# Attention output projection in three F32R passes, first-layer rows kept in DRAM, and squares summed by ScalarE

**Profiler page.** How to read it: one execution, slowest core, us unless ns; L and a number is a source line. 1 busy time by engine, 2 the same in 40 slices (tenths; PEclk the granted TensorE clock), 3 DMA queues, 4 the chain that set the end, 5 groups by cost and what they waited for, 6 DMA issues and landing times. The chain is left out here.

```text
span 927.0 us, 18156 instructions
## 1 busy us (share of the span) xinstructions
PE 852.9 (92%) x5811; PEld 714.1 (77%) x5818; DVE 686.5 (74%) x1582; ACT 459.3 (50%) x1007; POOL 598.9 (65%) x777
## 2 busy tenths in 40 slices
PE   2989999999999999999999999997899888899980
PEld 1767888888888888888888888886776667799970
DVE  5769788798888887887988888874475667555546
ACT  0625554555545554545555455454344655366643
POOL 3068787877877878878778788783071377244432
PEclk9999999999999999999999999999999998999996
DMA  9850202012022021020220220602620012244453
GB/s 318 284 168 8 57 7 64 15 47 63 0 63 57 6 63 46 17 63 2 61 63 0 63 57 6 148 17 79 166 91 1 24 52 75 81 117 126 121 176 136
DMA packets 56942, 69.63 MB, mean 75 GB/s; under 512 B 5686, under 2 KB 51430, under 8 KB 56006
## 3 DMA queue, kind: packets, MB, share of 16 engines
q1 hardware_dynamic: 50054, 58.23, 22.4%
q0 software_dynamic: 3472, 9.35, 2.7%
q10 hardware_dynamic: 3376, 1.54, 0.6%
HBM read 37.61 MB, written 31.50 MB: 75 GB/s over the span
## 5 line engine op out<-in xcount | busy, mean ns | idle before, releaser
L630 PE MATMUL psum<-w_split,x_parts 128*128 128x512 f32 x1152 | 297.3, 403 | 2.4 <-PEq L197 2.4
L630 PEld LDWEIGHTS psum<-w_split,x_parts 128*128 128x128 f32 x1152 | 209.5, 190 | 40.9 <-issue 2.5
L888 POOL TENSOR_TENSOR arena<-arena,rot_s 128x256 f32<-128x256 f32 x128 | 157.7, 1252 | 68.8 <-issue 35.8
L764 ACT ACTIVATE arena<-arena 128x1024 f32<-128x1024 f32 x64 | 68.0, 1063 | 126.4 <-DVE arena L848 126.4
L899 POOL TENSOR_TENSOR stats<-stats 128x8 f32<-128x8 f32 x64 | 123.1, 1924 | 5.0
L903 POOL TENSOR_TENSOR arena<-arena,stats 128x1024 f32<-128x1024 f32 x64 | 122.2, 1910 | 5.0
L661 PE MATMUL psum<-wo,arena 128*128 128x256 f32 x512 | 122.3, 382 | 1.4 <-ACT arena L759 1.4
L744 ACT ACTIVATE arena<-psum 64x128 f32<-64x128 f32 x256 | 69.2, 270 | 69.6 <-PE psum L678 67.2
L661 PEld LDWEIGHTS psum<-wo,arena 128*128 128x128 f32 x512 | 93.1, 192 | 12.0 <-ACT arena L759 1.8
L853 DVE TENSOR_TENSOR arena<-arena,rot_c 128x1024 f32<-128x1024 f32 x64 | 78.4, 1226 | 8.4
L791 DVE TENSOR_REDUCE stats<-arena 128x8 f32<-128x1024 f32 x64 | 77.6, 1213 | 0.0
(11 more groups left out here) (271 smaller groups left out, 1685.2 us busy)
## 6 DMA issues: line engine op xcount, KB each, us to landing
routed_rows<-wds_raw SPq DMA_DIRECT2D x17, 1032.0 KB, 7.3
arena<-routed_rows SPq DMA_DIRECT2D x39, 129.0 KB
arena<-y_rows SPq DMA_DIRECT2D x8, 512.0 KB, 4.6
x<-in_x SPq DMA_DIRECT2D x1, 2048.0 KB, 9.1
wo<-in_Wo SPq DMA_DIRECT2D x1, 2048.0 KB, 16.1
arena<-in_Wq SPq DMA_DIRECT2D x1, 2048.0 KB, 20.7
arena<-in_Wlk SPq DMA_DIRECT2D x1, 2048.0 KB, 17.3
arena<-in_Wlv SPq DMA_DIRECT2D x1, 2048.0 KB, 7.5
```

The source lines that it names most:

```text
L630: last = nc.tensor.matmul(bank[:, :], xs[:, k, :], w_split[:, i, part, k, g * GW:(g + 1) * GW], start=n == 0, stop=n == 5)
L764: nc.scalar.activation(squares, qk_b, ACT.Square).then_inc(squared, 1)
L888: last = nc.gpsimd.tensor_tensor(halves(part[:, i]), halves(src[:, i, :, 0:ROT])[:, :, ::-1, :], mem["rot_s"][:, i, :].rearrange("p (a b) ...
```

**Starting point.**

| what | value |
|---|---|
| time, median of 3 | 928.78 us |
| the profiled execution's own time | 928.95 us |
| span of the profile | 927.0 us |
| granted TensorE clock, mean | 0.979 |
| busy PE / PEld / DVE / ACT / POOL | 852.9 / 714.1 / 686.5 / 459.3 / 598.9 us |
| DMA, mean over the span | 75 GB/s |
| stretch 110 to 400 us: busy PE / DVE / ACT / POOL | 287.14 / 246.08 / 152.25 / 233.80 us of 290 |

**Computes.**

```python
q = apply_rope(rmsnorm(heads(x @ Wq + bq), qn_w), pos)
lk = apply_rope(rmsnorm(heads(x @ Wlk + blk), kn_w), pos)
lv = heads(x @ Wlv + blv)
...
merged = 0.5 * (ctx_c + ctx_l)          # compressed and local attention
out = merged.transpose(0, 2, 1, 3).reshape(B, S, NH * HD) @ Wo + bo
...
x = _layernorm(x + attention)            # x1, read again by the next two sublayers
x = _layernorm(x + mixing(x, ctx_2048))
x = _layernorm(x + feed_forward(x))      # 8 experts, 2 per token, and a shared one
```

**Modification.** Three things change. The output projection becomes three F32R matmuls for each head (high by high, high by low, low by high): ScalarE writes the high part of the context, VectorE now subtracts it to get the low part, and `wo` is split once, in the first tile's steps. To make room, x1 rows go to DRAM tile by tile and come back in four loads at the start of mixing, where `wh` and `wg` are now loaded as well. ScalarE squares the eight heads of a step one by one, the queries' four ahead of the keys', each with an accumulator output that replaces VectorE's sum; TensorE turns keys before queries, and ScalarE copies them in that order.

```diff
@@ -125,8 +121,7 @@
         }
         routed_rows = nc.dram_tensor("routed_rows", (ROWS, XD), F32, kind="Internal").ap()
         y_rows = nc.dram_tensor("y_rows", (2 * TOK + ROWS, D), F32, kind="Internal").ap()
-        mem["x1"] = mem["x1_row"][:, :, 0:D]
-        mem["x1_flat"] = mem["x1_row"][:, :, :].rearrange("p t d -> p (t d)")[:, 0:TILES * D]
+        mem["x1_rows"] = nc.dram_tensor("x1_rows", (TILES, P, D), F32, kind="Internal").ap()
         psum = ctx.enter_context(nc.psum_tensor("psum", [P, 8 * 512], F32))
         banks = [psum[:, i * 512:(i + 1) * 512] for i in range(8)]
...
         with nc.sbuf_tensor("qk_bias", [P, 2, NH * HD], F32) as qk_bias:
             mem["qk_bias"] = qk_bias
-            prologue(nc, a, scratch, mem, banks)
-            attention(nc, a, scratch, mem, banks)
+            with nc.sbuf_tensor("wo_raw", [P, NH, D], F32, side="right") as wo, \
+                    nc.sbuf_tensor("x_block", [P, TILES * D], F32, side="right") as x_block:
+                mem["wo"], mem["x1_flat"] = wo, x_block[:, :]
+                prologue(nc, a, scratch, mem, banks)
+            with nc.sbuf_tensor("wo_parts", [P, 2, NH, D], F32R, side="right") as wo_parts, \
+                    nc.sbuf_tensor("ctx_parts", [P, 2, GW], F32R, side="right") as ctx_parts:
+                mem["wo_parts"], mem["ctx_parts"] = wo_parts, ctx_parts
+                attention(nc, a, scratch, mem, banks)
+            for name, shape in (("wo", [P, NH, D]), ("x1_row", [P, TILES, XD]), ("wh", [P, RH, HD]), ("wg", [P, KD, D])):
+                mem[name] = ctx.enter_context(nc.sbuf_tensor(name, shape, F32, side="right"))
+            mem["x1"] = mem["x1_row"][:, :, 0:D]
             mixing(nc, a, mem, psum)
...
@@ -247,6 +251,9 @@
             sp.wait_ge(cw_by_act, NH // 8)
             sp.wait_ge(cw_by_dve, NH // 8)
             store_cw(sp, scratch, mem, 0)
+            sp.wait_ge(cw_by_act, 5)
+            sp.wait_ge(cw_by_dve, 3)
+            store_cw(sp, scratch, mem, 1)
         @block.scalar
         def _(act):
...
@@ -591,6 +598,12 @@
                 wait(sp, o_ready, t)
                 sp.dma_start(cw_t, at(cwr, t)).then_inc(cw_loaded, 16)
+            def keep(t):
+
+                wait(sp, x1_ready, t)
+                dst = mem["x1_rows"][t - 1] if isinstance(t, int) else mem["x1_rows"][bass.ds(t - 1, 1)][0]
+                sp.dma_start(dst, h_sb).then_inc(x1_stored, 16)
+
             rows_of = mem["routed_rows"].rearrange("(t p r) d -> t p r d", p=P, r=8)
             nothing = mem["wds_raw"][:, :, :].rearrange("p i d -> p (i d)")[:, 0:XD].unsqueeze(1).to_broadcast([P, 8, XD])
...
@@ -607,10 +619,12 @@
             with sp.Fori(1, TILES - 1) as t:
                 tokens(t + 1)
                 rest(t)
+                keep(t)
                 clear(t)
             for t in range(TILES - 1, ROWS // (8 * P)):
                 clear(t)
             rest(TILES - 1)
+            keep(TILES - 1)
             sp.dma_start(first_ctx(mem), a["ctxT"].rearrange("(h p) n -> p h n", p=P)[:, :, 0:P]).then_inc(mem["ctx_loaded"], 16)
...
@@ -641,25 +656,28 @@
                     if has(s0, g, 2):
                         wait(pe, normed, s - 1)
-                        wait(pe, ctx_copied, s - 3)
                         wait(pe, kT_copied, s - 2)
                         src = rot[g % 2]
-                        for j in range(G):
-                            last = nc.tensor.transpose(bank_t0[:, j * P:(j + 1) * P], src[:, j * HD:(j + 1) * HD], ident[:, :])
-                        last.then_inc(q_turned, 1)
                         for j in range(G):
                             last = nc.tensor.transpose(bank_t1[:, j * P:(j + 1) * P],
                                                        src[:, GW + j * HD:GW + (j + 1) * HD], ident[:, :])
                         last.then_inc(k_turned, 1)
+                        wait(pe, ctx_split, s - 3)
+                        for j in range(G):
+                            last = nc.tensor.transpose(bank_t0[:, j * P:(j + 1) * P], src[:, j * HD:(j + 1) * HD], ident[:, :])
+                        last.then_inc(q_turned, 1)
                     if has(s0, g, 4):
-                        wait(pe, ctx_copied, s - 3)
+                        wait(pe, ctx_split, s - 3)
+                        if isinstance(t, int) and t == 1:
+                            pe.wait_ge(wo_split, g + 1)
                         if g == 0:
                             wait(pe, h_summed, t - 1)
                         for j in range(G):
-                            nc.tensor.matmul(bank_o[:, 0:D], ctxT[:, j * P:(j + 1) * P], wo[:, g * G + j, :],
-                                             start=g == 0 and j == 0, stop=False)
+                            for m, (c, w) in enumerate(((ctx_hi, wo_hi), (ctx_hi, wo_lo), (ctx_lo, wo_hi))):
+                                nc.tensor.matmul(bank_o[:, 0:D], c[:, j * P:(j + 1) * P], w[:, g * G + j, :],
+                                                 start=g == 0 and j == 0 and m == 0, stop=False)
                         if g == ST - 1:
                             wait(pe, pcT_copied, t)
...
@@ -722,13 +740,13 @@
                     s = s0 + g
                     if has(s0, g, 2):
-                        wait(act, q_turned, s - 1)
+                        wait(act, k_turned, s - 1)
                         wait(act, scored, s - 2)
-                        nc.scalar.activation(qT, bank_t0[:, :], ACT.Copy).then_inc(qT_copied, 1)
-                        wait(act, k_turned, s - 1)
                         nc.scalar.activation(kT[(g + 2) % ST][:, :, :, 0:S],
                                              bank_t1[:, :].rearrange("p (h b k) -> p h b k", h=G, b=2),
                                              ACT.Copy).then_inc(kT_copied, 1)
+                        wait(act, q_turned, s - 1)
+                        nc.scalar.activation(qT, bank_t0[:, :], ACT.Copy).then_inc(qT_copied, 1)
                     if has(s0, g, 3):
                         wait(act, p_turned, s - 2)
@@ -756,14 +774,24 @@
                         nc.scalar.activation(e_sb, shifted, ACT.Exp, scale=SCALE).then_inc(exped, 1)
                     if has(s0, g, 3):
                         wait(act, ctx_ready, s - 2)
-                        nc.scalar.activation(ctxT, bank_t0[:, :], ACT.Copy, scale=0.5).then_inc(ctx_copied, 1)
+                        nc.scalar.activation(ctx_hi, bank_t0[:, :], ACT.Copy, scale=0.5).then_inc(ctx_copied, 1)
                     if has(s0, g, 0):
                         wait(act, q_biased, s + 1)
-                        wait(act, k_biased, s + 1)
-                        wait(act, summed_sq, s)
-                        nc.scalar.activation(squares, qk_b, ACT.Square).then_inc(squared, 1)
+                        wait(act, ms_ready, s)
+                        for h in range(2 * G):
+                            if h == G:
+                                wait(act, k_biased, s + 1)
+                            last = nc.scalar.activation(squares[:, h * HD:(h + 1) * HD], qk_b[:, h * HD:(h + 1) * HD], ACT.Square,
+                                                        accum_out=ss[:, h:h + 1])
+                        last.then_inc(summed_sq, 1)
                         wait(act, v_proj, s + 1)
                         nc.scalar.activation(v_sb[g], bank_v[:, :], ACT.Copy).then_inc(v_copied, 1)
+                        if isinstance(t, int) and t == 0:
+
+                            if g == 0:
+                                act.wait_ge(mem["cw_stored"], 16 * 2 * NC)
+                            nc.scalar.activation(wo_hi[:, g * G:(g + 1) * G, :], wo[:, g * G:(g + 1) * G, :],
+                                                 ACT.Copy).then_inc(wo_high, 1)
             tiles(act, tile)
...
@@ -786,9 +814,6 @@
                         split(t)
                     if has(s0, g, 1):
-                        wait(dve, squared, s)
-                        wait(dve, ms_ready, s - 1)
-                        nc.vector.tensor_reduce(ss, heads(squares, 2 * G), AX_X, ALU.add).then_inc(summed_sq, 1)
...
@@ -798,6 +823,7 @@
                         wait(dve, o_ready, t)
                         wait(dve, res_loaded, t * 16)
+                        wait(dve, x1_stored, (t - 1) * 16)
                         nc.vector.tensor_tensor(h_sb, bank_o[:, 0:D], x_res, ALU.add).then_inc(h_summed, 1)
                         wait(dve, h_summed, t)
...
@@ -819,7 +845,7 @@
                         if isinstance(t, int) and t == 0 and g < 2:
                             dve.wait_ge(bias_loaded[g], 32 if g == 0 else 32 * (ST - 1))
-                        wait(dve, squared, s)
+                        wait(dve, summed_sq, s)
                         wait(dve, sin_part, s)
                         wait(dve, q_proj, s + 1)
                         nc.vector.tensor_tensor(qk_b[:, 0:GW], bank_q[:, :], mem["qk_bias"][:, 0, g * GW:(g + 1) * GW],
...
@@ -842,6 +868,11 @@
```

(53 more changed lines are left out.)

**After the run.** The kernel needs nearly the same time, 0.42% more.

The changed kernel takes 931.60 us, the median of 20 runs (928.92 to 935.35), against 928.67 us for the kernel before in 20 runs of the same sessions (922.58 to 933.05). The ratio is 1.0042, 95% interval 1.0028 to 1.0056: a little slower, by 2.6 to 5.2 us. The profiled execution of the changed kernel took 928.92 us (span 927.1 us), the fastest of its runs. What it was ahead lies behind mixing, in the feed-forward, which took 231.1 us in this profile (696.05 to 927.1) and 234.4 us in that of before (692.60 to 927.0), on code that the change leaves alone; the places inside attention and mixing can be compared.

The account below looks back on a forecast made before the run. The prediction took attention to be bound by TensorE. It summed 928.8 - 16 (attention) + 2 (splitting wo) + 9 (loads at mixing's start) to about 923 us, and predicted 922 us, range 903 to 941.

Parts of the forecast that it names:

- 2 us for splitting `wo`: In attention's first steps, splitting the output weights into high and low parts was to cost about 2 us in all.
- 9 us for the loads at the start of mixing: At mixing's start, loading 2 MB of x1 plus wh and wg at about 250 GB/s was to cost 9 us, mostly exposed.
- The gain forecast for attention, 16 us: In attention, each step was to fall by about 0.25 us, 16 us in all over 64 steps.
- Attention is bound by TensorE.: In attention, TensorE, busy 287 of 290 us, was to set the pace, so projection savings count unless another chain comes up.
- The saving of the projection, about 0.25 us per step net.: In each attention step, the shorter output projection was to save about 0.25 us after delays on other engines.
- a gross saving of 0.45 us: In each attention step, twelve new projection matmuls at 1.45 us were to replace 1.9 us, before delays on other engines.
- VectorE's lost sum is off the path.: In each attention step, removing VectorE's 1.2 us sum was to bring no time, being off the path.
- The squares at 0.27 us a head: In each attention step, ScalarE's eight squares were to take about 0.27 us each, the keys' four alone 1.1 us.
- The feared case: In attention, accumulator reads cost about 0.15 us a head, the queries' copy ends 0.5 us late, and the kernel takes 940 us.

**Why the prediction was wrong.**

The forecast was 922 us, faster by 0.7%, in a range of 903 to 941; measured were 931.6 us, slower by 0.42% (0.28 to 0.56), an outcome within 0.5% that had been given a chance of 0.18. The steps that failed are the two losses of its sum: 2 us for splitting `wo` in the first tile (the first 128 tokens) and 9 us for the loads at the start of mixing, the stage behind attention. In the traces the first tile lost 5.7 us and mixing 14.5 us, and the end of attention, which had no term, 1.9 us: 22.1 us instead of 11. The gain forecast for attention, 16 us, came to 18.8. (The sum itself gives 923.8 us, not 922, and the attention step that it calls 9.05 us long is 9.14 us by the starts of the tiles; neither changes the miss.)

- **The main cause.** Attention did become faster, by 18.8 us in the trace from the second tile to the last one's fourth step. Two costs took it back: x1's way through DRAM, the largest part of what lengthened mixing from 39.6 to 54.1 us, and the first tile, 5.7 us longer, 3.5 of which are three of the four splits of `wo`. With x1 filled from SBUF instead of loaded, the kernel took 924.6 us (ratio to the kernel before 0.9962); with three quarters of the splits left out, 927.0 us (0.9988). Against the changed kernel's 1.0042 these are 7.4 and 5.0 us (5.5 and 3.1 by the medians), together more than the 3.9 us (2.9 by the medians) by which it is slower.
- **"Attention is bound by TensorE."** True for the changed kernel (TensorE busy 289.6 of 290 us in the middle), and nearly so before (287.1). But it hid that a part of TensorE's work waited for VectorE once in each tile.
- **The saving of the projection, about 0.25 us per step net.** With the new squares in place, the rest of the change (the three-pass projection, with the low part and the new order of keys and queries) shortened a tile from 36.13 us (the kernel with only the squares changed) to 35.30, 0.21 us per step. That this is near 0.25 is luck. The forecast took a gross saving of 0.45 us and lost half of it on other engines; the gross term was too large, as the old eight passes took 1.73 us between starts (408.76 to 410.49), not the 1.9 us of their busy time, and the new twelve 1.52 us. That is 0.21 us, and all of it arrived.
- **"VectorE's lost sum is off the path."** This step failed too. In the kernel before, replacing only the sum and the square by the eight accumulating squares took the kernel from 928.6 to 921.9 us, and a tile by 0.44 us. In the changed kernel, putting the old square and sum back cost 27 us (958.7). The sum of 1.2 us delayed GpSimd's scaling so that it met a VectorE multiplication, which then took 1.80 instead of 0.43 us (848 ns in the mean, 459 without the sum). The Trainium skill, page SBUF — State Buffer, section "Who interferes with whom", says that a VectorE instruction with two SBUF inputs contends with a GpSimd instruction that reads SBUF; the trace agrees, with 1.80 against 0.43 us. So the half of the change that looked like a mere exchange of engines is what makes the other half possible. Of the 17.8 us that the 14 middle tiles gained, the squares alone give 6.2 and the rest of the change 11.7: the sum's 16 us for attention came near because this missed gain made up for a projection share that was too large.
- **The squares at 0.27 us a head.** Measured 0.29 us from start to start, with an accumulator read of 0.19 us that overlaps the neighbouring squares. The feared case, in which these reads cost 0.15 us a head (a price that came from no row) and with it the whole saving, didn't come: TensorE's scores start 0.39 us behind the transposes, against 0.31 us before, so 0.08 us per step is lost there.
- **"About 2 us for splitting wo."** Too small. The one copy of 1.04 us in each early step stood in front of the copies that TensorE waits for; in the third step TensorE waited 3.63 us (1.88 before, 2.69 with one split instead of four), and then ran 5 us at a granted clock of 0.50, the 1.2 GHz level. Leaving out three of the four splits shortened the first tile from 37.6 to 34.1 us and the kernel by 5.0 us. The remaining 2.2 us of the first tile stay open: the squares alone, in the kernel before, leave it at 31.9 us, so they belong to the rest of the change. The split that stayed is in them, and so is the same meeting of VectorE and GpSimd, which in the changed kernel appears in the first tile (one VectorE multiplication of 2.68 instead of 1.23 us, one of 1.51 instead of 0.43), and a granted clock that was still 0.71 for 5 us with one split.
- **"9 us, most of it exposed" for the loads at the start of mixing.** The reason given was right, and so was the size for x1's reload itself: 7.4 us by the kernel without it (5.5 by the medians), 10.7 us by that trace's stretch. (The 2.49 MB of x1, `wh` and `wg` at the forecast's 250 GB/s are 10 us, not 9.) But mixing grew by 14.5 us: 2.2 more are filler matmuls at the lower clock, and 1.6 are not separated, the `wh` and `wg` loads among them. The reload's cost goes with its volume and isn't the visible wait at the start: with only the first quarter kept from the queues, the start's wait of 5.9 us vanished and the kernel gained just 1.3 us (nothing by the medians), as the waits for the down weights and the context grew; with only the other three quarters kept away, it gained 6.0 us. The store of the last x1 doesn't hold the stage back: with the same store, the kernel whose first quarter was kept away began mixing 1.42 us after the start of its last x1, the kernel before 1.41 us.
- **Left out of the sum:** TensorE's clock where attention runs dry. In the changed kernel's profile it is granted 0.50 from 634 to 644 us, around its last matmuls, and 1.00 around those of the kernel before, so the 55 filler matmuls at the end took 5.41 us instead of 3.24, and mixing began 3.57 us after the start of the last x1. With the 1.9 us more up to that x1, this is 4.1 us of the trace's loss; that all of the 1.9 are the clock's isn't shown. The size varies: in the six traces with the changed kernel's end of attention the stretch up to the last x1 took 30.0 to 33.7 us and the filler 3.24 (twice), 4.80 or 5.4 us; in the two with the old one it took 28.4 and 29.0 us and the filler 3.24. But a lower clock isn't an accident of one execution: the mean over the whole span was 0.959 to 0.966 in all 20 runs of the changed kernel, and 0.971 to 0.984 in the 44 runs of the kernel before beside the experiments.

**What to carry to other kernels.**

Memory that is freed by sending rows to DRAM is paid for where they come back. Here that stage already waited for its weights, and the price, 5.5 to 7.4 us, was close to the volume over the rate of the transfers (2 MB at 250 GB/s, about 8 us), however early or late the first wait looked. Work added once, in the first pass of a pipeline, can cost more than its length when it stands in an engine's queue ahead of what TensorE waits for; here the granted clock was 0.50 for 5 us behind that wait. And before calling an instruction off the path, look at the longest occurrences of the groups around it: a mean of 848 ns whose members lie between 0.43 and 1.80 us names a collision, and it can appear in another place, as here in the first tile, when the timing changes.

**What the runs showed of the hardware.**

- A VectorE multiplication with both inputs in SBUF took 1.80 us when it started 0.4 us behind a GpSimd multiplication of 1.90 us, and ended 0.3 us behind it; in a step where they don't meet it took 0.43 us.
- An F32R matmul of 256 columns takes 0.127 us from start to start, with a weight load of its own for each; a float32 one of 256 columns is two records of 0.216 us each.
- ScalarE's square of 128 elements with an accumulator output is two instructions in the trace, 299 and 189 ns, and a pair comes every 0.29 us, so that eight take about 2.4 us where one square of 1,024 elements took 1.06 us.
